# Layer norm 1 of a transformer layer: another order of normalise, evacuation and transpose

**Profiler page.** How to read it: one execution, slowest core, us unless ns; L and a number is a source line. 1 busy time by engine, 2 the same in 40 slices (tenths; PEclk the granted TensorE clock), 3 DMA queues, 4 the chain that set the end, 5 groups by cost and what they waited for, 6 DMA issues and landing times.

```text
span 2837.4 us, 35196 instructions; the slowest of 8 cores (2830.1 to 2837.4 us)
## 1 busy us (share of the span) xinstructions
PE 2681.7 (95%) x13472; PEld 1236.9 (44%) x13472; DVE 752.6 (27%) x1464; ACT 534.9 (19%) x1013; POOL 155.8 (5%) x296
## 2 busy tenths in 40 slices
PE   3778989898899999999999999999999999999999
PEld 1334444444444444444444444444444444444444
DVE  3341777777744411111111011101111111101111
ACT  2222555555532221110000000000001010000000
POOL 1000000000000010000000000000000000000000
PEclk9999999999999999999999999999999999999999
DMA  9220101030553485444444556666444444446651
GB/s 215 75 75 6 22 10 31 1 53 1 118 165 127 171 187 108 76 74 77 80 75 75 126 118 121 128 128 137 75 74 78 79 75 76 80 76 130 125 122 63
DMA packets 72939, 257.61 MB, mean 91 GB/s; under 512 B 8388, under 2 KB 8900, under 8 KB 66244
## 3 DMA queue, kind: packets, MB, share of 16 engines
q0 software_dynamic: 43584, 159.40, 33.1%
q1 hardware_dynamic: 29192, 95.94, 10.0%
HBM read 376.95 MB, written 37.75 MB: 146 GB/s over the span
## 4 chain that ended last, share of the span: by engine, by line
PE 87%; ACT 4%; DVE 4%; issue 3%; DMA 2%; DVEq 0%; ACTq 0%; SPq 0%; POOLq 0%
PE pb L601 21%; PE pb L613 21%; PE pb L641 21%; PE pb L488 7%; PE pb L473 5%; PE pb L430 2%; PE pb L444 2%; PE pb L517 2%; DVE stats L712 2%; ACT xn L810 1%; ACT ex L836 1%; PE pb L519 1%; DVE pb L710 1%; ACT q L819 1%; PE pb L505 1%
## 5 line engine op out<-in xcount | busy, mean ns | idle before, releaser
L601 PE MATMUL pb<-xn2T,wr 128*128 128x512 bf16 x2816 | 622.1, 379 | 1.1 <-DVE x L684 1.1
L613 PE MATMUL pb<-xn2T,wr 128*128 128x512 bf16 x2816 | 622.1, 379 | 0.0
L601 PEld LDWEIGHTS pb<-xn2T,wr 128*128 128x128 bf16 x2816 | 275.5, 98 | 333.6 <-issue 1.5
L613 PEld LDWEIGHTS pb<-xn2T,wr 128*128 128x128 bf16 x2816 | 275.5, 98 | 332.0
L892 ACT ACTIVATE silu<-pb,gs_sb 128x512 f32<-128x512 f32 x176 | 120.8, 687 | 1385.9 <-PE pb L601 1385.9
L641 PE MATMUL pb<-wr,h_a 128*128 128x512 bf16 x1536 | 332.8, 379 | 2.0 <-DVE h_b L753 2.0
L473 PE MATMUL pb<-xnT,wqb 128*128 128x512 bf16 x1024 | 241.8, 379 | 51.0 <-ACT q L819 51.0
L641 PE MATMUL pb<-wr,h_b 128*128 128x512 bf16 x1280 | 277.6, 379 | 0.0
L488 PE MATMUL pb<-wot,ao 128*128 128x512 bf16 x1024 | 227.1, 381 | 4.2 <-DMA wot<-wot 2.3
L641 PEld LDWEIGHTS pb<-wr,h_a 128*128 128x128 bf16 x1536 | 150.1, 98 | 183.7 <-issue 2.9
L753 DVE SCALAR_TENSOR_TENSOR h_a<-pb,us_sb,silu 128x512 bf16<-128x512 f32 x96 | 72.1, 751 | 587.8 <-PE pb L613 587.8
(11 more groups left out here) (67 smaller groups left out, 1488.9 us busy)
## 6 DMA issues: line engine op xcount, KB each, us to landing
wr<-gt POOLq DMA_DIRECT2D x88, 512.0 KB, 6.3
wr<-ut POOLq DMA_DIRECT2D x88, 512.0 KB, 6.3
wr<-dnt POOLq DMA_DIRECT2D x88, 512.0 KB, 6.4
xb<-xo SPq DMA_DIRECT2D x16, 1024.0 KB, 6.3
x<-xo SPq DMA_DIRECT2D x16, 1024.0 KB, 5.6
x1spill<-x SPq DMA_DIRECT2D x16, 1024.0 KB, 5.3
x1r<-x1spill SPq DMA_DIRECT2D x64, 256.0 KB, 15.2
out<-osb SPq DMA_DIRECT2D x64, 256.0 KB, 12.6
```

The lines of the kernel that those rows point to most:

```text
L601: ins = e.matmul(ph(4 * (i % 2) + grp), lhsT=wring[w % NSLOT][:, 128 * dc:128 * dc + 128], rhs=xn2T[grp][:, :, dc, :], start=(dc == 0), st ...
L613: ins = e.matmul(ph(4 * (i % 2) + 2 + grp), lhsT=wring[(w + 1) % NSLOT][:, 128 * dc:128 * dc + 128], rhs=xn2T[grp][:, :, dc, :], start=(dc ...
```

**Old kernel.**

| | us |
|---|---|
| time, median of 3 runs (lowest, highest) | 2839.2 (2838.33, 2839.31) |
| time of the profiled execution | 2838.93 |
| its span, slowest core (core 3) | 2837.4 |
| its span, fastest core | 2830.1 |
| TensorE busy | 2681.7 (95%) |
| VectorE busy | 752.6 (27%) |
| ScalarE busy | 534.9 (19%) |
| GpSimd busy | 155.8 (5%) |
| first transpose starts | 34.52 |
| first matmul of the Q projection starts | 250.94 |
| granted TensorE clock, share of full speed, whole span of core 3 | 0.993 |

**Task.**

```python
def _layernorm(x, axis=-1, eps=1e-5):
    m = jnp.mean(x, axis=axis, keepdims=True)
    v = jnp.var(x, axis=axis, keepdims=True)
    return (x - m) / jnp.sqrt(v + eps)
...
    x = L0_attn_x                      # (4, 4096, 2048) float32
    x = x + _L0_attn_ref(_layernorm(x), wq, wk, wv, wo)   # 16 heads, 4 KV heads, window 256, 4 sinks
    x = x + _L0_ffn_ref(_layernorm(x), gate_w, up_w, down_w, gate_s, up_s, down_s)  # 5632 inner
```

**Patch.**

- The normalise of ScalarE no longer stands behind the evacuation of tile b-2; it comes first, and ScalarE then evacuates tile b-3.
- VectorE copies the transposed tile b-2 in the round of tile b, instead of tile b-1.
- The transposes of even and odd tiles go to two different pairs of PSUM banks, so a transpose waits for the copy of the tile two before.
- The identity has a semaphore of its own, and TensorE waits for it alone. The loads of the two scale vectors of the feed-forward part move behind all tile loads, with a semaphore that the feed-forward part waits for.
- GpSimd issues the Q weights only after eight tiles have been transposed.

```diff
     tps = pbt[3].bitcast(BF16)
+    tpa = [tps, pbt[2].bitcast(BF16)]
...
             if b == 0:
                 e.dma_start(out=cst_sb, in_=dcst).then_inc(c_ld, 16)
-                e.dma_start(out=idb, in_=dide).then_inc(c_ld, 16)
-            if b == 3:
-                e.dma_start(out=gs_sb, in_=dgs).then_inc(c_ld, 16)
-                e.dma_start(out=us_sb, in_=dus).then_inc(c_ld, 16)
+                e.dma_start(out=idb, in_=dide).then_inc(id_ld, 16)
+        e.dma_start(out=gs_sb, in_=dgs).then_inc(f_ld, 16)
+        e.dma_start(out=us_sb, in_=dus).then_inc(f_ld, 16)
...
     def gpsimd(e):
...
+        e.wait_ge(tp_done, 8)
         for hd in range(NH):
...
     def tensor(e):
-        e.wait_ge(c_ld, 64)
+        e.wait_ge(id_ld, 16)
...
                 e.wait_ge(xn_done, b + 1)
-                if b:
-                    e.wait_ge(xt_done, b)
+                if b >= 2:
+                    e.wait_ge(xt_done, b - 1)
                 for c in range(DC):
-                    ins = e.transpose(out=tps[:, 128 * c:128 * c + rw],
+                    ins = e.transpose(out=tpa[b % 2][:, 128 * c:128 * c + rw],
...
     def vector(e):
-        e.wait_ge(c_ld, 32)
-
         def xn_transposed(b):
             e.wait_ge(tp_done, b + 1)
-            view = tps.rearrange("p (c q) -> p c q", c=DC)[:, :, 0:_rows(b)]
+            view = tpa[b % 2].rearrange("p (c q) -> p c q", c=DC)[:, :, 0:_rows(b)]
...
-            if b:
-                xn_transposed(b - 1)
+            if b >= 2:
+                xn_transposed(b - 2)
             e.wait_ge(sd_done, b + 1)
...
+        xn_transposed(NB - 2)
         xn_transposed(NB - 1)
...
     def scalar(e):
-        e.wait_ge(c_ld, 32)
+        e.wait_ge(c_ld, 16)
...
-        for b in range(NB + 1):
+        for b in range(NB + 3):
             if b < NB:
                 rw, k = _rows(b), b % 2
                 e.wait_ge(mv1_done, b + 1)
                 e.activation(l_sd[k][0:rw], l_mv[k][0:rw, 1:2], AF.Sqrt,
                              bias=cst_sb[0:rw, 1:2]).then_inc(sd_done, 1)
-            if b >= 2:
-                v_out(b - 2)
-                if b - 2 in (3, 7, 11, 15):
-                    k_out((b - 2) // 4)
-            if b < NB:
                 e.wait_ge(nb_done, b + 1)
                 if b >= 2:
                     e.wait_ge(tp_done, b - 1)
                 e.activation(xn[k][0:rw, :], xbuf[b % 3][0:rw, :], AF.Identity,
                              bias=l_nb[k][0:rw], scale=l_rs[k][0:rw]).then_inc(xn_done, 1)
-        v_out(NB - 1)
+            if b >= 3:
+                v_out(b - 3)
+                if b - 3 in (3, 7, 11, 15):
+                    k_out((b - 3) // 4)
         k_out(4)
```

More of the change, by code:

```diff
@@ L280, in sem @@
         return stack.enter_context(nc.semaphore(name))
-    c_ld, mk_ld = sem("c_ld"), sem("mk_ld")
+    id_ld, c_ld, f_ld, mk_ld = sem("id_ld"), sem("c_ld"), sem("f_ld"), sem("mk_ld")
     wk_ld, wv_ld = [sem(f"wk_ld{i}") for i in range(4)], [sem(f"wv_ld{i}") for i in range(4)]
@@ L745, in vector @@
             add_o(m)
+        e.wait_ge(f_ld, 32)
         for sp in range(NSPAN):
```

**After the run.** The kernel now needs 2.8% less time.

| | before | after |
|---|---|---|
| median, us (lowest, highest; runs) | 2839.26 (2838.33, 2867.10; 4) | 2766.90 (2765.86, 2767.61; 4) |
| time of the profiled execution, us | 2838.93 | 2767.61 |
| its span on the slowest core, us | 2837.4 (core 3) | 2766.1 (core 6) |
| TensorE busy, us | 2681.7 | 2660.6 |
| first transpose starts | 34.52 | 14.62 |

The kernel became faster by 72.4 us. The ratio is 0.9722 with a 95% interval of 0.9663 to 0.9781; it still holds the one run of before at 2867.1 us, which draws it down, and the two medians give 2766.9 / 2839.26 = 0.9745.

What follows compares the result with a forecast made beforehand. With layer norm 1's waits for the normalise hidden, TensorE was to set the pace, as in the rest of the kernel. Gains of 40 + 7 + 17 = 64 us gave 2775 us, range 2765 to 2787 us.

Steps and rivals of the forecast that it cites:

- the middle stretch: End of first to end of fourth K projection: TensorE sets the pace, about 40 of 43.5 us go.
- the tail: Two more full tiles and the sink tile behind the fourth K projection: about 7 us gained.
- the head: Before the first K projection: it starts near 55 instead of 71.15 us, 16 to 17 us gained.
- bare matmuls: First to fourth K projection: matmuls at undisturbed durations need 95.7 of the 139.2 us.
- short waits and some time at the lower clock: First to fourth K projection: what stays of the 43.5 us after about 40 us go.
- two normalised tiles standing ready: Layer norm 1: the next normalise, some 3 us of ScalarE and a VectorE copy, hides behind two V products.
- so putting off the five Q weights clears 16 us: Head: weight loads of 3.2 us each fill DMA engines; five put off clear 16 us ahead of the tiles.
- The stated way to a slower end: Layer norm 1: in-order queues keep idle time, put-off Q weights squeeze tile loads, 16 us; some 2846 us, slower 0.02.

**Why the direction was right and the gain too small.**

**The main cause.** The kernel gained 72.4 us (2839.26 to 2766.90) because ScalarE now normalises the next tile before it evacuates older products, so that TensorE finds a normalised tile ready. With that one order put back and all else left changed, the time was 2828.5 against 2765.9 us, each the lowest: 62.7 us. With the orders of ScalarE and VectorE alone in the kernel before, it was 2776.0 against 2838.3 us: 62.3 us. In the middle stretch, from the end of the first K projection to the end of the fourth (twelve tiles), the waits of TensorE for a normalised tile fell from 35.2 us to 0.

**The forecast as a whole** was 2775 us (2765 to 2787), a gain of 64 us, from 40 in the middle stretch, 7 in the tail behind it and 17 at the head. Measured were 45.6, 7.5 and 17.9, together 71.0. The median of 2766.9 us lies just within the range. The ratio's centre, 0.9722, would put the time at 2760 us, below it, but that ratio is drawn down by the one run of before at 2867.1 us; the medians give 0.9745. Of the 7.0 us that the three terms missed, 5.6 lie in the middle stretch.

**The middle stretch: mechanism right, size too small.** The forecast counted 95.7 us of bare matmuls in 139.2 us, so 43.5 us to win, and took 40 of them; 45.6 went (139.2 to 93.6). The step that failed was holding back 3.5 us for "short waits and some time at the lower clock": neither came. The other 2.1 us are in the bare work, 93.6 and not 95.7 us, and mostly in the transposes: each of the twelve transposes was priced at 1.05 us, but without a gap ahead of it it starts 0.16 us before the projection ahead of it is over, and adds 0.89 us. The gain is made up of the 35.2 us of waits, 8.3 us from five V projections that had run in part at the lower clock (5.05 to 5.15 instead of 3.47 us), and some 2 us from this overlap. The forecast also had two normalised tiles standing ready; the trace shows one, and one was enough.

So a removed gap paid more than its own length: 35.2 us of gaps, 43.5 us with the clock. The Trainium skill, "TensorE: Matmul & The Clock Gate", section "What's actually happening", says that a clock gate passes a share of the pulses according to how busy the array has been of late. The trace agrees: granted clock 0.93 with a gap in every tile, 1.00 without.

**The tail**, from the end of the fourth K projection to the Q projection: 7 us forecast, 7.5 us measured (26.8 to 19.3).

**The head: the number came out nearly right by luck, the reason was wrong.** Forecast was that the first K projection starts 16 to 17 us earlier, because putting off the five Q weights clears 16 us of loads ahead of the tiles. It started 17.9 us earlier (71.15 to 53.23), but not by that. With the Q weights early again and the rest changed, the kernel took 2766.6 us (lowest of the changed kernel 2765.9, highest 2767.6) and that projection started at 52.6 us: in the changed kernel their place is worth nothing. The failing step is "so putting off the five Q weights clears 16 us": it added up bytes and took full DMA engines for a wait. In the changed kernel TensorE waits at the head for the V weights, complete at 36.4 us, and early Q weights only stand behind the V weights in the same queue.

The Trainium skill, "DMA: Bandwidth & Descriptors", section "Two DMAs through the same engine are not ordered", says that within one queue of one DMA engine descriptors start in order. The landing times agree: 18.8 us for the V weights (18.3 with the Q weights put off), 58.5 us for the Q weights behind them.

What made the 17.9 us: 8.9 the two orders (first K projection at 62.27 us with them alone), 6.8 the first transpose's wait for the scale vectors (60.06 us with it put back in the changed kernel). The remaining 2.2 us lie between these two kernels, which differ in the bank pair, the Q weights and the first waits of VectorE and ScalarE for constants. Their traces, each of one core, show two pieces of it: with the orders alone the load of tile 5 takes 11.63 instead of 9.98 us and VectorE's statistics of that tile start 1.4 us later (51.94 against 50.51 us), and with one bank pair a transpose and a V projection follow the copy instead of the V projection alone, 0.8 us more. That the early Q weights slow that load is likely, but no run shows it. Single starts differ from core to core (56.9 to 60.3 us in one execution); the means over the eight cores are 70.7 us before, 62.0 with the orders alone, 59.1 with the wait for the scale vectors put back and 51.6 after the change, so by them the three pieces are 8.6, 7.5 and 2.9 us.

**The stated way to a slower end**, that the in-order queues keep their tie and the put-off Q weights squeeze the tile loads, did not happen: VectorE waited 0.8 us for tiles between 67 and 160 us, and TensorE not at all.

**What to carry to other kernels.**

Where an engine both feeds the bottleneck and clears up behind it, let it feed first and clear an older item later; check in each in-order queue that the new order closes no ring, which, by the program's order and not by a run, is why two queues had to change here together. Full DMA engines are no proof that a byte taken away brings time: look at which transfer is waited for, and what stands in front of it in its own queue. A second buffer is worth nothing where the one buffer is already cleared under longer work: with one bank pair again the changed kernel took 2766.8 us. That holds for the kernel as it stands; in the kernel with the two orders alone, whose first transpose came 20 us later, two transposes at the head did wait for a copy, 1.48 and 2.44 us.

**What the runs showed of the hardware.**

Short gaps cost more than their length, but not each time: before the change, of twelve V projections with about the same 2.9 us gap ahead of their transposes, five ran in part at 1.2 GHz (5.05 to 5.15 us) and seven at 2.4 GHz (3.45 to 3.47 us). What picks them was not tested.

The V weights limit the start now. TensorE waits 9.8 us in three pieces for them, while tile loads and weights share full DMA engines (245 GB/s from 10 to 38 us):

```profile
PE pb L432 <- DMA wvt_sb<-wvt: 9.8, 3, 4.5
```

Whether loading them ahead of tiles 2 to 5 would bring that back was not tried.
